# Half-height score products, one key copy, a padded down projection and row maxima over two banks

**Trace summary.** How to read it: one execution, slowest core, us unless ns; L and a number is a source line. 1 busy time by engine, 2 the same in 40 slices (tenths; PEclk the granted TensorE clock), 3 DMA queues, 4 the chain that set the end, 5 groups by cost and what they waited for, 6 DMA issues and landing times.

```text
span 759.8 us, 14462 instructions
## 1 busy us (share of the span) xinstructions
PE 664.0 (87%) x3558; PEld 373.3 (49%) x3559; DVE 305.8 (40%) x1129; ACT 359.3 (47%) x818; POOL 501.0 (66%) x603
## 2 busy tenths in 40 slices
PE   2788888888886999999999999999999999999980
PEld 2444545545443555555555455545555555555540
DVE  4578888888885411112222222222222222222210
ACT  4688888888874233333333333333333333333330
POOL 5227777777764700118888888888888888888872
PEclk9899999999999899999999999999999999999995
DMA  3234445344343111214444444454444444442115
GB/s 114 82 103 126 148 108 167 106 120 153 103 157 114 35 50 55 60 52 78 78 80 79 73 74 79 77 81 77 77 77 74 78 74 79 75 80 57 42 29 111
DMA packets 52890, 66.14 MB, mean 87 GB/s; under 512 B 16432, under 2 KB 43184, under 8 KB 52608
## 3 DMA queue, kind: packets, MB, share of 16 engines
q0 software_dynamic: 28016, 31.74, 24.6%
q1 hardware_dynamic: 24848, 34.08, 15.0%
HBM read 44.24 MB, written 27.81 MB: 95 GB/s over the span
## 4 chain that ended last, share of the span: by engine, by line
issue 31%; PE 23%; DMA 15%; POOL 11%; DVE 11%; ACT 6%; POOLq 1%; DVEq 0%; ACTq 0%
DMA out<-qT_or_xg_yy,ixa 13%; PE ps L681 7%; POOL qT_or_xg_yy L462 5%; DVE nm L976 4%; PE ps L726 3%; PE ps L859 3%; POOL out L477 3%; POOL acc L477 2%; PE ps L724 2%; ACT pr_or_xT_sg L544 2%; PE ps L711 2%; PE ps L759 2%; DMA qT_or_xg_yy<-n_rows,ixg 2%; PE ps L655 1%; ACT qT_or_xg_yy L591 1%
## 5 line engine op out<-in xcount | busy, mean ns | idle before, releaser
L681 PE MATMUL ps<-wgu_s,pr_or_xT_sg 128*128 (+1 forms) x640 | 219.8, 466 | 0.0
L896 DVE TENSOR_TENSOR at_n2T_or_h<-pr_or_xT_sg,ps 128x176 f32<-128x176 f32 x160 | 54.0, 338 | 366.1 <-ACT pr_or_xT_sg L525 366.1
L462 POOL DMA_INDIRECT qT_or_xg_yy<-n_rows,ixg x128 | 125.7, 982 | 104.6 <-issue 102.7
L626 ACT ACTIVATE qT_or_xg_yy<-ps,wj 128x256 f32<-128x256 f32 x128 | 60.7, 474 | 160.7 <-PE ps L726 160.7
L681 PEld LDWEIGHTS ps<-wgu_s,pr_or_xT_sg 128*128 128x128 f32 x640 | 110.1, 192 | 35.2 <-issue 1.2
L393 POOL DMA_INDIRECT pair_table<-dat,slot x96 | 95.3, 992 | 35.0 <-issue 31.0
L477 POOL DMA_INDIRECT out<-qT_or_xg_yy,ixa x64 | 101.7, 1590 | 20.3 <-issue 19.2
L477 POOL DMA_INDIRECT acc<-qT_or_xg_yy,ixa x64 | 101.3, 1582 | 20.4 <-issue 19.2
L726 PE MATMUL ps<-wdn_s,n_rem_or_hT 48*128 (+1 forms) x320 | 111.7, 429 | 0.0
L525 ACT ACTIVATE pr_or_xT_sg<-ps 128x176 f32<-128x176 f32 x160 | 50.8, 318 | 127.6 <-PE ps L681 127.6
L976 DVE TENSOR_REDUCE nm<-ps 128x4 f32<-128x512 f32 x128 | 87.3, 685 | 30.0 <-PE ps L759 27.8
(11 more groups left out here) (146 smaller groups left out, 764.4 us busy)
## 6 DMA issues: line engine op xcount, KB each, us to landing
wgu_s<-wgu SPq DMA_DIRECT2D x17, 704.0 KB, 4.8
wdn_s<-wdn SPq DMA_DIRECT2D x17, 256.0 KB, 4.9
xq<-x SPq DMA_DIRECT2D x16, 128.0 KB
xr<-x SPq DMA_DIRECT2D x16, 128.0 KB, 2.5
out<-x SPq DMA_DIRECT2D x16, 128.0 KB, 2.3
n_rows<-n SPq DMA_DIRECT2D x16, 128.0 KB, 1.7
n_transposed<-at_n2T_or_h SPq DMA_DIRECT2D x16, 128.0 KB
pr_or_xT_sg<-n_transposed SPq DMA_DIRECT2D x16, 128.0 KB, 2.1
```

Of the source, the lines that this page charges most:

```text
L462: g.indirect_dma_start(xg[:, r % 4, :], None, n2_d, bass.IndirectOffsetOnAxis(ap=ixg[:, r // 4, r % 4:r % 4 + 1], axis=0)).then_inc(g_in[r ...
L681: last = t.matmul(ps[:, GB + w, 0:GU], x[:, c * P:(c + 1) * P], wgu_s[:, bass.ds(e, 1), c, :].rearrange("p a f -> p (a f)"), start=(c == 0 ...
```

**Starting point.**

| what | value |
|---|---|
| time, median of 3 runs (lowest, highest) | 762.98 us (759.28, 763.82) |
| the profiled execution: time, span | 761.68 us, 759.8 us |
| TensorE, VectorE, ScalarE, GpSimd busy, whole span | 87%, 40%, 47%, 66% |
| stretch 100 to 140 us (attention): the same four | 32.8, 34.1, 34.6, 29.8 us of 40 |
| stretch 300 to 340 us (shared tiles) | 40.0, 6.9, 13.4, 4.1 us of 40 |
| stretch 340 to 700 us (routed tiles) | 345, 88, 123, 291 us of 360 |
| weight loads of L759 waiting for the row maxima, 100 to 200 us | 15.1 us in 22 waits |
| row maximum L976, 128 of them | mean 685 ns |
| granted TensorE clock over the run | 0.977 |

**Task.**

```python
x = x + xattn(layernorm(x), ctx, ctx)       # scores = q @ k.T / sqrt(8); softmax; @ v
h = layernorm(x)                            # 2048 tokens x 256
scores = softmax(h @ wg_router.T); w, idx = top_k(scores, 6); w = w / sum(w)
# token order decides the slot in an expert; capacity 768 pairs for each expert
ye = (silu(xe @ w_gate) * (xe @ w_up)) @ w_down          # 256 -> 176 -> 256, per expert
y  = sum over the token's six experts of w * ye
sh = (silu(h @ ws_gate) * (h @ ws_up)) @ ws_down         # 256 -> 352 -> 256
x  = x + y + sh
```

**Modification.** Four things. The keys are kept once for a pair of heads, and copied out of PSUM by one ScalarE instruction over 128 partitions instead of two over 64; the score products and the mask product use the 64 rows of their own head. The next scores of `key_scores` are issued between the score product and the mask product of a head. The last 48 rows of the down projection's weights are padded with zero rows to 128, and its product runs over 128 rows. A row maximum is taken for two heads by one instruction that reads both banks, and `key_scores` of an even head waits for the maxima of all heads before it.

```diff
--- before.py
+++ after.py
@@ -77,7 +77,7 @@
 
         wgu_s = sb("wgu_s", [P, NE2, 2, GU])
         wdn0_s = sb("wdn0_s", [P, NE2, D])
-        wdn1_s = sb("wdn1_s", [F1, NE2, D])
+        wdn1_s = sb("wdn1_s", [P, NE2, D])
         wr_s = sb("wr_s", [P, 2, NEXP])
 
         idf = sb("idf", [P, P])
@@ -106,7 +106,7 @@
             "p (u k s) -> p u k s", u=2, k=KV // 2)
         xg, yy = arena[:, 0:4, :], arena[:, 4:8, :]
 
-        kT = sb("kT", [P, 2, KV, S], BF16)
+        kT = sb("kT", [P, 2, KV // 2, S], BF16)
         nm = sb("nm", [P, G, KV])
         mm = sb("mm", [P, G, P], BF16)
         mT = sb("mT", [P, G * S], BF16)
@@ -593,13 +593,10 @@
                         act.wait_ge(sig["lgmax"], b)
                         a.activation(pe_[:, :], ps[:, DB, 0:NEXP], ACT.Exp, bias=nlm[:, :],
                                      accum_out=zs[:, :]).then_inc(sig["pexp"], 1)
-                    if kv == 6 and has(b, 2):
+                    if kv == 7 and has(b, 2):
                         act.wait_ge(sig["k_tr"], b + 3)
 
-                        a.activation(kT[0:KPAD, u, 0:KV:2, :], psb[0:KPAD, CQ, 0:KV // 2 * S].rearrange("p (k s) -> p k s", s=S),
-                                     ACT.Copy)
-                    if kv == 7 and has(b, 2):
-                        a.activation(kT[KPAD:P, u, 1:KV:2, :], psb[KPAD:P, CQ, 0:KV // 2 * S].rearrange("p (k s) -> p k s", s=S),
+                        a.activation(kT[:, u, :, :], psb[:, CQ, 0:KV // 2 * S].rearrange("p (k s) -> p k s", s=S),
                                      ACT.Copy).then_inc(sig["k_ev"], 1)
                     if kv == 6 and isinstance(b, int) and b == B:
                         silu(0, 0, 0, True)
@@ -723,7 +720,7 @@
                     pe.wait_ge(sig["pp_ready"], B)
                 t.matmul(ps[:, bank, 0:D], hT[:, w, 0:P],
                          wdn0_s[:, bass.ds(e, 1), :].rearrange("p a f -> p (a f)"), start=first, stop=False)
-                t.matmul(ps[:, bank, 0:D], hT[0:F1, w, P:2 * P],
+                t.matmul(ps[:, bank, 0:D], hT[:, w, P:2 * P],
                              wdn1_s[:, bass.ds(e, 1), :].rearrange("p a f -> p (a f)"), start=False, stop=last_one).then_inc(sig["dn"], 1)
 
             expert = {}
@@ -749,15 +746,16 @@
             def key_scores(b, kv, o):
 
                 n = KV * b + kv
-                if due(n - 1):
-                    pe.wait_ge(sig["rowmax"], n - 1)
+                if kv % 2 == 0 and due(n):
+                    pe.wait_ge(sig["rowmax"], n)
                 if kv == 0:
                     pe.wait_ge(sig["k_ev"], b + 1)
                 if kv == KH:
                     pe.wait_ge(sig["q_ev"], 2 * b + 2)
+                rows = slice(KPAD * (kv % 2), KPAD * (kv % 2 + 1))
                 for g in range(G):
-                    last = t.matmul(ps[:, SM + kv % 2, g * S:(g + 1) * S], qT[:, o, kv // 2, g * S:(g + 1) * S],
-                                    kT[:, o, kv, :], start=True, stop=True)
+                    last = t.matmul(ps[:, SM + kv % 2, g * S:(g + 1) * S], qT[rows, o, kv // 2, g * S:(g + 1) * S],
+                                    kT[rows, o, kv // 2, :], start=True, stop=True)
                 last.then_inc(sig["s1"], 1)
 
             def o_transposes(half):
@@ -784,8 +782,7 @@
                     pair = kv // 2
                     if kv == 0 and has(b, 1):
                         key_scores(b + 1, 0, o)
-                    if kv + 1 < KV and has(b, 1):
-                        key_scores(b + 1, kv + 1, o)
+                    rows = slice(KPAD * (kv % 2), KPAD * (kv % 2 + 1))
                     if has(b, 0):
                         n = KV * b + kv
                         if due(n - 1):
@@ -794,9 +791,12 @@
                             pe.wait_ge(sig["m_ev"], b + 1)
                             if isinstance(b, int) and b == 0:
                                 pe.wait_ge(sig["const_sel"], 3)
-                        t.matmul(ps[:, SE + kv % 2, :], kT[:, u, kv, :], qT[:, u, pair, :],
+                        t.matmul(ps[:, SE + kv % 2, :], kT[rows, u, pair, :], qT[rows, u, pair, :],
                                  start=True, stop=False)
-                        t.matmul(ps[:, SE + kv % 2, :], kvsel[:, kv, :], mT[:, :],
+                    if kv + 1 < KV and has(b, 1):
+                        key_scores(b + 1, kv + 1, o)
+                    if has(b, 0):
+                        t.matmul(ps[:, SE + kv % 2, :], kvsel[rows, kv, :], mT[rows, :],
                                  start=False, stop=True).then_inc(sig["s2"], 1)
                     if kv == 0 and has(b, 1):
                         q_transposes(b + 1, 1)
@@ -873,7 +873,6 @@
             v.memset(qs[:, :, :], 0.0)
             v.memset(ks[:, :, :], 0.0)
             v.memset(mm[:, :, :], 0.0)
-            v.memset(kT[:, :, :, :], 0.0)
             v.memset(run[:, 0, :], 0.0).then_inc(sig["const_dve"], 1)
             v.memset(init[:, :, 1:2], 0.0).then_inc(sig["init_add"], 1)
             dve.wait_ge(sig["init_iota"], 1)
@@ -968,13 +967,15 @@
                 def rowmax(kv):
                     if has(b, 1):
                         n = KV * (b + 1) + kv
+                        if kv % 2 == 0:
+                            return
                         if due(n + 1):
                             dve.wait_ge(sig["s1"], n + 1)
-                        if kv == 0:
+                        if kv == 1:
                             if due(b + 1):
                                 dve.wait_ge(sig["mm_ready"], b + 1)
-                        v.tensor_reduce(nm[:, :, kv], ps[:, SM + kv % 2, :].rearrange("p (g t) -> p g t", g=G),
-                                        X, ALU.max, negate=True).then_inc(sig["rowmax"], 1)
+                        v.tensor_reduce(nm[:, :, kv - 1:kv + 1], ps[:, SM:SM + 2, :].rearrange("p b (g t) -> p g b t", g=G),
+                                        X, ALU.max, negate=True).then_inc(sig["rowmax"], 2)
 
                 def heads_of(half):
                     return ps[:, OB + half, :].rearrange("p (g k d) -> p k g d", g=G, k=KH)
@@ -1166,7 +1167,7 @@
         "wrT": np.ascontiguousarray(np.asarray(L0_ffn_wg_router).T.reshape(2, P, NEXP).transpose(1, 0, 2)),
         "wgu": np.ascontiguousarray(np.concatenate([rows(gate), rows(up)], axis=3)),
         "wdn0": np.ascontiguousarray(down[:, :F0].transpose(1, 0, 2)),
-        "wdn1": np.ascontiguousarray(down[:, F0:].transpose(1, 0, 2)),
+        "wdn1": np.ascontiguousarray(np.pad(down[:, F0:], ((0, 0), (0, P - F1), (0, 0))).transpose(1, 0, 2)),
     }
     nc = bacc.Bacc("TRN2", target_bir_lowering=False, num_devices=1, dynamic_dma_scratch_size=DGE_RING)
     args = {n: nc.dram_tensor(n, v.shape, mybir.dt.from_np(v.dtype), kind="ExternalInput").ap() for n, v in arrays.items()}

```

**Forecast.** Attention was taken as bound by TensorE and VectorE waiting in turn, shared tiles by TensorE, routed tiles by GpSimd. From 763 us, 5 us (attention) and 6.4 us (shared tiles) came off: 751.6, say 752 us, between 739 and 765.

**After the run.** Slower: a run takes 2.0% more time than it did.

The kernel with the change took 779.9 us (median of 4 executions, 772.25 to 786.46) where the kernel before took 761.28 us (4 executions). The execution of 786.46 us, 1.8% above the shortest, counts as slow and is left out of the ratio, which is 1.020 with a 95% interval of 1.016 to 1.025. So the change makes the kernel slower, by about 2%.

What follows compares the result with a forecast made beforehand.

Steps and rivals of the forecast that it cites:

- the sum: Whole kernel: 763 less 5 us in attention and 6.4 us in shared tiles, routed tiles unchanged, giving 751.6 us.
- The second step that failed: Attention, row maxima: a pair costs about 1.2 us, so four pairs leave VectorE 0.6 us less a block.
- a gain of 0.3 us a block: Attention: net of fewer copies and paired maxima against waits and row-count changes; over 17 blocks 5 us.
- The strongest way to slower: Attention: pair wait holds scores and mask product 0.5 us, four times a block; net loss 1 us a block, 774 us.
- The shared tiles: TensorE full; padding removes 0.29 us of emptying a tile, 0.2 us can be had, 6.4 us over 32 tiles.
- The routed tiles: 53% of the time; GpSimd's back-to-back gather and scatter take 3.16 us a tile, so the padding brings nothing.

**Why the prediction was wrong.**

The prediction was 752 us, and the kernel took 779.9 us.

**The main cause is TensorE's clock, and the sum had no term for it.** All sizes in it were read at 2.4 GHz, and taken for granted there. In the kernel after the granted clock of the attention is 0.74 to 0.84 in stretches of 40 us, where it was 1.00, and a block takes 15.0 to 17.2 us instead of 13.6. With six unused products put into TensorE's wait for a pair of maxima the clock was full again and the kernel took 758.0 us, 22 us less with more work, and inside the range that was given, 739 to 765 us; with half-height products as filler it took 759.4 us. The Trainium skill, TensorE: Matmul & The Clock Gate, What's actually happening, says that the clock is set by how busy the array has been lately; the filler runs agree.

**Two parts of the change, the wait for a pair of maxima and the half-height products, make most of the falls together.** The pair wait leaves TensorE idle for 1.71 us once a block, and each of the nine falls of the clock in the attention lies inside this wait or within 0.8 us behind it. With the maxima taken singly again the kernel took 758.5 us, and the clock was full from 96 us on. With full-height products and the pair kept, the wait was as long (1.69 us), but the clock was lowered in two of the 14 blocks behind the first only, and the kernel took 770.2 us. In the profiled execution of the change 13 of these 14 had a lowered clock. Neither part alone is harmless: with half-height products and single maxima four of the 14 blocks had a lowered clock too, at waits of 0.6 to 1.0 us, and its ten executions had a clock of 0.954 to 0.971 against 0.970 to 0.984 before; the kernel before, with waits of up to 0.89 us and full height, had no lowered clock in these blocks. What it is in the half-height products that makes the fall so much likelier (their rows, or that two of them run at once and leave the array idle sooner) was not told apart.

**The second step that failed is what the pair brings.** "A pair costs about 1.2 us, and VectorE has 0.6 us less a block" was right in size: the pair takes 1220 ns, and four of them 0.6 us less than eight of 685 ns. But this time was not what a block waits for. With the paired maxima alone in the kernel before, blocks at the full clock took 14.2 us instead of 13.6 and the kernel 775.3 us, against 764.2 us for the kernel before, measured beside it. So the pair, forecast as a part of a gain of 0.3 us a block, costs 0.6 us a block at full height before any effect of the clock. Beside half-height products and one key copy it costs 0.1 us: 13.77 us a block with filler, against 13.65 us with single maxima.

**The strongest way to slower named the pair wait, and came near the time (774 us) by luck.** It had the scores and the mask product held by 0.5 us four times a block, and no word of the clock. The trace has one long wait of 1.7 us a block instead. In the kernel with paired maxima and full-height products (770.2 us, 14.25 us a block), putting the mask product ahead of the next scores left the kernel at 770.2 us and its blocks at 14.48 us, so the held exponentials are not the price. What is left is that both score banks come free late: in the kernel after, VectorE begins the maximum of heads 2 and 3 only 1.56 us after the scores of head 3 are complete, because its program puts other work ahead, and frees the banks 2.79 us after them. This is inferred by exclusion and from the wait of 1.63 to 1.71 us in front of head 4. No run moved the pair's maximum ahead of that other work, so it is open how much of the wait is the pairing and how much its place in VectorE's program.

**The half-height products and the single key copy together brought nothing at the full clock with single maxima:** 13.65 us a block against 13.62. With the pair they did help: 13.77 us with filler, against 14.25 us at full height. The two were not tested apart, so one may have gained what the other cost.

**The shared tiles came out as forecast.** The step was that the padding saves 0.29 us of emptying the array, of which 0.2 us can be had because the transpose then waits for VectorE. A tile went from 2.61 to 2.41 us, in every kernel with the padding, and stayed at 2.61 us in the one that had the paired maxima alone. The transposes' weight load begins 0.05 us after VectorE has h (313.37 us), where before it began 0.26 us after it. The stretch from the last copy of the maxima (L533) to the first scatter became 5.8 us shorter, forecast 6.4. The Trainium skill, TensorEngine Tiling (Array Packing), Key Properties, says that a change of tiling mode empties TensorE; the trace agrees: TensorE's weight loads stood idle for 0.33 us before the one of the 48-row product, whose product followed its neighbour by 0.53 us, and the padded product follows by 0.43 us.

**The routed tiles were forecast not to move, and did not.** GpSimd still issues its gather and scatter back to back, and from the first scatter to the end it is 418.0 us against 418.8.

So the sum of the profiled executions is 33.1 us lost in 15 blocks, of which 29.7 us are the clock (233.7 against 204.0 us with filler, if the filler itself costs nothing) and 3.3 us what is left at the full clock, less 1.7 us at the start, 5.8 us around the shared tiles and 0.8 us behind.

**What to carry to other kernels.**

An idle stretch of TensorE has a second price beside its length: in this kernel what ran behind it ran at half the clock, after idle stretches of 1.7 us and, with half-height products, after some of 0.6 to 1.0 us. When a change joins two short waits into one long one, look at the longest gap it leaves on TensorE and at the granted clock after it, not at the sum of busy times. Where a gap can't be closed, products that compute nothing can be worth their place: here six of them brought the kernel from 779.9 to 758.0 us. And a reduction over two buffers gives up the double buffering that let its producer run ahead; look where it then stands in its engine's program.

**What the runs showed of the hardware.**

- The clock halved within a wait of 1.71 us, after a stretch in which TensorE had worked nearly without a gap at 1.00; in the next block it fell 0.7 us behind the end of the same wait. TensorE worked on at half rate for about 7 us after the first of these falls and about 14 us after the second before the clock was 1.00 again.
- The same wait of 1.7 us did not have the same outcome: with full-height products the clock was lowered in two of the 14 blocks behind the first, with half-height ones in 13 of 14.
- A VectorE maximum over 1024 columns in two PSUM banks takes 1220 ns, over 512 columns in one bank 685 ns: joining two saves only 0.15 us.
- In the half-height order a score product (183.43 us) and the scores of the next head (183.44 us) start 0.01 us apart, on different halves of the rows, and the mask product follows at 183.65 us, 0.22 us later. The Trainium skill, TensorE: Matmul & The Clock Gate, Part 3: Packing small matmuls, says that small matmuls packed into different parts of the array run concurrently, and these rows agree.
